# GELU's full result in the free half of its PSUM bank, and all block splits of w2 on DVE

## The chip, the cores and the metric

The kernel runs on 8 cores of one Trainium2 chip. Each core works alone on its own 256 rows of the input; no data passes between cores. The metric is the device time in microseconds of the slowest core, as the median of several runs. The engines of a core are called PE (TensorE, matmuls; PEld is its loading of weights), DVE (VectorE), ACT (ScalarE), POOL (GpSimd) and SP (SyncE, which issues the loads). Each runs its own instructions in the order in which they are written, and waits on semaphores for the others. SBUF is the working memory; PSUM, 8 banks of 512 fp32 columns on each of 128 partitions, takes what PE writes.

## The reference

A gated mixer and then a gated feed-forward network of six blocks, in fp32. The change is in the second part:

```
x = x + tanh(g_xattn) * mixer(ctx, ctx, layernorm(x), kernel, D)          # long convolution, 8 channels a head
x = x + tanh(g_ffn)   * ffn(layernorm(x))

def ffn(x):                                                               # 2048 rows of 512 in all
    for i in range(6):
        h = gelu(x @ W1[i].T + B1[i])                                     # hidden width 2048, exact GELU
        x = h @ W2[i].T + B2[i] + x
        if i < 5:
            x = layernorm(x) * LN_G[i] + LN_B[i]
    return x
```

## The kernel before

**Precision by splitting.** PE multiplies in a shorter format (fp32r) at full rate. To keep fp32 accuracy most operands are split into two parts, `hi`, the operand rounded to fp32r, and `lo`, the operand less `hi`, and a product is made of three matmuls: hi x hi, hi x lo, lo x hi. ACT makes the `hi` parts (it copies a tensor into fp32r), and DVE or POOL make the `lo` parts by a subtraction with two operands. So there are splits of the weights, `w_hi` (`split_hi`, L650) and `w_lo` (`split_lo`, L355), of the block's input, `xT_hi` (L682) and `xT_lo` (L930), and of the hidden layer, `h_hi` and `h_lo`.

**Tiles.** A core has two row halves, A and B, of 128 rows. The hidden width is cut into 16 tiles of 128. For a tile t, an *up* on PE makes 128 hidden values for its rows (in PSUM), ACT applies GELU, and a *down* for each row half adds the tile's part of the output to an accumulator bank (banks 7 and 0). The first tiles of a block (7 in block 0, 3 in the others) have an up for A and one for B, with unsplit fp32 weights (L530); the others have one up for both halves, BOTH, of 12 matmuls of 256 columns (L542 to L544). A down has 3 matmuls of 512 columns (L557 to L559). The weights of a pair of tiles are split together, 1024 columns, so a block has 8 splits of w2, called p = 0 to 7 (into `w_hi_a`, `w_lo_a` for p under 4, `w_hi_b`, `w_lo_b` otherwise), and 5 or 7 of w1 (`w_hi`, `w_lo`).

**GELU and its two results.** For each up, numbered n through the whole kernel, `gelu` on ACT reads the up's PSUM bank twice: once into `h_hi` (L662, rounded) and once into `h_full` (L663, fp32, in SBUF, in a ring of `H_SLOTS` = 5 slots). `hidden_lo` (L366) then forms `h_lo = h_full - h_hi`: on POOL for units of row half A (all of block 0's, and those with t > 0 elsewhere), on DVE for all others. The ups use two PSUM banks in turn, 2 and 3 (`H_BANKS`); an up waits until the GELU of the up two before it is done.

**The order of the work.** `steps(L)` lists what PE does in block L, by hand: the ups of A, those of B, then the ups of BOTH with one or two downs between (the down of tile t-1 for A, behind up t), then the last downs of B with the transposition (`turn`) of the next block's rows of A among them. `splits_behind` lists which weight splits ACT does behind which GELU; DVE follows the same list, and makes the `lo` part of an item in the same place if `split_engine` gives it the item. `split_engine` gives DVE all of w1 and the odd items of w2, and POOL the even items of w2 (and 2 of the 4 first splits of the kernel, ahead of block 0). POOL's own order in a block is: h_lo of A, the splits of w2 with p = 2 and 4, `residual` of A, p = 6, `residual` of B, p = 0 of the next block. `residual` (L765) makes what the block adds to its output, `xn * gamma + (beta + b2)`: L776 once a block, L777 and L778 for each row half, all 128x512; block 0 has one addition a half (L772), block 5 two more operations a half (L782, L783).

**Loads.** SP loads the weights in pieces of 1 MB (four tiles) into two buffers of each kind, and issues a load when the splits that read the buffer are done.

The splits behind the ups in blocks 1 to 5, by the list:

```
    LATER_SPLITS = {(B, 0): [("w1", 2)], (B, 1): [("w2", 2)], (BOTH, 3): [("w1", 3)],
                    (BOTH, 4): [("w2", 3), ("w2", 4)], (BOTH, 5): [("w1", 4)], (BOTH, 6): [("w1", 5), ("w2", 5)],
                    (BOTH, 7): [("w1", 6)], (BOTH, 8): [("w2", 6)], (BOTH, 9): [("w1", 7)], (BOTH, 10): [("w2", 7)]}
    NEXT_SPLITS = {(BOTH, 11): [("w2", 0)], (BOTH, 12): [("w2", 1)], (BOTH, 13): [("w1", 1)]}
```

Of the kernel before, what the change touches and what calls it, by code (L numbers as in the profile page):

```python
# [17 lines left out]
P = 128  # L18
F32 = mybir.dt.float32
F32R = mybir.dt.float32r  # L20
ALU = mybir.AluOpType
ACT = mybir.ActivationFunctionType
# [9 lines left out]
def flat(ap):  # L32
    return ap.rearrange("p a n -> p (a n)")


def mixer_mlp_kernel(nc, x, ctx_in, gates, taps, skip, w1, w2, bias1, bias2, gamma, beta, gamma_cols, beta_cols, out):
    NT, _, D = x.shape
    NL, NQ = w1.shape[0], w1.shape[1]
    HEADS = taps.shape[0]
# [16 lines left out]
    def plain(L):  # L56

        return 7 if L == 0 else 3

    LATE_DOWN = 6  # L60
    H_SLOTS = 5
# [39 lines left out]
    def units(L):  # L101
        return [(t, who) for what, t, who in steps(L) if what == "up"]

    up_no, down_no = {}, {}
# [13 lines left out]
    def cols(who):  # L118
        return slice(0, 2 * P) if who == BOTH else slice(who * P, (who + 1) * P)
# [18 lines left out]
    def split_engine(item):  # L138

        if item in EARLY_SPLITS:  # L140
            return "dve" if item[2] >= 2 else "pool"
        return "pool" if item[0] == "w2" and item[2] % 2 == 0 else "dve"

    hi_no, lo_no, w1_slot = {}, {}, {}
    lo_count = {"pool": 0, "dve": 0}
    for item in EARLY_SPLITS + [s for L in range(NL) for t, who in units(L) for s in splits_behind(L, t, who)]:
        hi_no[item] = len(hi_no) + 1
        lo_count[split_engine(item)] += 1
        lo_no[item] = lo_count[split_engine(item)]
        if item[0] == "w1":  # L150
            w1_slot[item] = len(w1_slot) % W1_SLOTS
# [3 lines left out]
    def lo_engine(L, t, who):  # L155
        return "pool" if who == A and (L == 0 or t > 0) else "dve"

    h_no, h_count = {}, {"pool": 0, "dve": 0}
# [4 lines left out]
            h_no[L, t, who] = h_count[e]  # L163
    unit_list = [(L, t, who) for L in range(NL) for t, who in units(L)]

    def unit_of(L, t, X):
        return (L, t, X) if t < plain(L) else (L, t, BOTH)

    with ExitStack() as ctx:
        def sb(name, shape, dt=F32, scope=ctx):  # L170
            return scope.enter_context(nc.sbuf_tensor(name, shape, dt))

        def sem(name):
            return ctx.enter_context(nc.semaphore(name))
# [7 lines left out]
        xT_lo = sb("xT_lo", [P, LC, 2 * P], F32R)  # L182
        h_hi = sb("h_hi", [P, NH, 2 * P], F32R)
        h_lo = sb("h_lo", [P, NH, 2 * P], F32R)
        h_full = sb("h_full", [P, H_SLOTS, 2 * P])
        y1 = sb("y1", [P, NT, D])
        base = sb("base", [P, NT, D])
        xn = sb("xn", [P, NT, D])
# [44 lines left out]
        def split_views(item):  # L233

            name, L, p = item
            raw = (w1_raw if name == "w1" else w2_raw)[:, (p // 2) % 2, (2 * p) % 4:(2 * p) % 4 + 2, :]
            if name == "w1":
                s = w1_slot[item]
                return raw, w1_hi[:, s], w1_lo[:, s]
            (hi, at), (lo, _) = w2_half("hi", 2 * p), w2_half("lo", 2 * p)  # L240
            return raw, hi[:, at:at + 2, :], lo[:, at:at + 2, :]

        ps = ctx.enter_context(nc.psum_tensor("ps", [P, 8, 512], F32))
        Y_BANK, C_BANK, Q_BANK, O_BANK, S_BANK = 0, 4, 5, 6, 7
        ps_o, ps_s = ps[:, O_BANK, :], ps[:, S_BANK, :]


        H_BANKS, T_BANK, T_BANK_DVE, ACC_BANKS = (Y_BANK + 2, Y_BANK + 3), O_BANK, C_BANK, (S_BANK, Y_BANK)

        def y_bank(unit):  # L250

# [35 lines left out]
        y_used = sem("y_used")  # L287
# [16 lines left out]
        gelu_done = sem("gelu_done")  # L304
        h_ready = {"pool": sem("h_ready_pool"), "dve": sem("h_ready_dve")}
# [14 lines left out]
        def norm_no(L, X):  # L320
            return 2 * L + X + 1
# [29 lines left out]
        def split_lo(eng, item):  # L351

            eng.wait_ge(w_hi_ready, hi_no[item])
            raw, hi, lo = split_views(item)
            eng.tensor_tensor(flat(lo), flat(raw), flat(hi).bitcast(F32), ALU.subtract  # L355
                              ).then_inc(w_lo_ready[split_engine(item)], 1)

        def wait_split(eng, item):
            eng.wait_ge(w_lo_ready[split_engine(item)], lo_no[item])

        def hidden_lo(eng, L, t, who):

            eng.wait_ge(gelu_done, up_no[L, t, who])
            n, c = up_no[L, t, who] - 1, cols(who)
            wide = c.stop - c.start
            eng.tensor_tensor(h_lo[:, t, c], h_full[:, n % H_SLOTS, 0:wide], h_hi[:, t, c].bitcast(F32), ALU.subtract  # L366
                              ).then_inc(h_ready[lo_engine(L, t, who)], 1)

        block = ctx.enter_context(nc.Block())
# [77 lines left out]
        def _(pe):  # L447
# [68 lines left out]
            def up(L, t, who):  # L516
                n = up_no[L, t, who]
                if n == 1:
                    pe.wait_ge(y_used, 4 * NT - 2)
                if n > 2:  # L520
                    pe.wait_ge(gelu_done, n - 2)
                bank = H_BANKS[n % 2]
                if who != BOTH:
                    pe.wait_ge(dma_w1[(t // 4) % 2], 16 * (2 * L + t // 8 + 1))
                    for c in range(LC):
                        if t == 0 and c < HALF:
                            pe.wait_ge(xT_act, HALF * (norm_no(L, who) - 1) + c + 1)
                        elif t == 0 and L:
                            pe.wait_ge(xT_dve, HALF * (norm_no(L, who) - 1 - NT) + c - HALF + 1)
                        last = pe.matmul(ps[:, bank, 0:P], w1_raw[:, (t // 4) % 2, t % 4, c * P:(c + 1) * P],  # L530
                                         xT_full[:, c, cols(who)], start=(c == 0), stop=(c == LC - 1))
                    last.then_inc(up_done, 1)
                    return
                item = ("w1", L, t // 2)
                wait_split(pe, item)
                if t == plain(L):
                    pe.wait_ge(xT_lo_ready, norm_no(L, B))
                acc_h = ps[:, bank, 0:2 * P]
                for c in range(LC):
                    cs = slice(c * P, (c + 1) * P)  # L540
                    hi, lo = w1_hi[:, w1_slot[item], t % 2, cs], w1_lo[:, w1_slot[item], t % 2, cs]
                    pe.matmul(acc_h, hi, xT_hi[:, c, :], start=(c == 0), stop=False)  # L542
                    pe.matmul(acc_h, hi, xT_lo[:, c, :], start=False, stop=False)  # L543
                    last = pe.matmul(acc_h, lo, xT_hi[:, c, :], start=False, stop=(c == LC - 1))  # L544
                last.then_inc(up_done, 1)
# [57 lines left out]
        def _(act):  # L603
# [48 lines left out]
            def gelu(L, t, who):  # L652

                n, c = up_no[L, t, who], cols(who)
                wide = c.stop - c.start
                act.wait_ge(up_done, n)
                if n > H_SLOTS:
                    old = unit_list[n - 1 - H_SLOTS]
                    act.wait_ge(h_ready[lo_engine(*old)], h_no[old])
                bias = b1[:, NH * L + t:NH * L + t + 1]  # L660
                source = ps[:, H_BANKS[n % 2], 0:wide]
                act.activation(h_hi[:, t, c], source, ACT.Gelu, bias=bias)  # L662
                act.activation(h_full[:, (n - 1) % H_SLOTS, 0:wide], source, ACT.Gelu, bias=bias  # L663
                               ).then_inc(gelu_done, 1)

            def rows_out(L, X):
# [59 lines left out]
        def _(pool):  # L726
# [20 lines left out]
            def variance_power(L, X):  # L747

                pool.wait_ge(stats2, norm_no(L, X))
                link(pool.tensor_scalar(var_eps[:], mv2[:, 1:2], EPS, None, ALU.add))  # L750
                pool.tensor_tensor(ln2[:, 0:1], var_eps[:], half_power[:], ALU.pow).then_inc(power_ready, 1)
# [53 lines left out]
            add_up(4)  # L805
            add_up(6)
            hidden_lo(pool, 0, 0, A)
            hidden_lo(pool, 0, 1, A)
            split_lo(pool, EARLY_SPLITS[1])
            for L in range(NL):  # L810
                K = plain(L)
                if L:
                    variance_power(L, B)
                for t in range(K):
                    if t >= (1 if L else 2):
                        hidden_lo(pool, L, t, A)
                    if L == 0 and t == 2:
                        variance_power(L, B)
                if L:
                    split_lo(pool, ("w2", L, 2))  # L820
                split_lo(pool, ("w2", L, 4))
                residual(L, A)
                split_lo(pool, ("w2", L, 6))
                residual(L, B)
                if L < NL - 1:
                    split_lo(pool, ("w2", L + 1, 0))
                    variance_power(L + 1, A)


# [235 lines left out]
```

## Time and profile before

| | |
|---|---|
| median of 3 runs | 369.72 us (367.64, 369.72, 370.04) |
| profiled execution: span of the slowest core, number 6 | 367.7 us |
| spans of the eight cores in it | 362.7 to 367.7 us |
| busy share of the span: PE, DVE, ACT, POOL | 88%, 70%, 54%, 43% |
| mixer, up to 54 us | 54.0 us |
| block 0, 54 to 104 us | 50.0 us |
| blocks 1 to 4, each | 52.2 us |
| block 5 with the end, from 312.8 us | 54.9 us |

The span runs from the first to the last instruction of the slowest core; the fastest of the three runs has 367.64 us, so the span is the time within a tenth of a microsecond. Times in the rows are microseconds from the span's start. A timeline row reads: start, duration, engine, line, operation, out<-in with the operation's size, number of instructions, and in brackets how long the engine had been idle and what ended that. Instructions that stand behind each other on one engine overlap by some 0.1 us in these rows.

### The profile page before, as it was taken

To read this page: it belongs to the slowest core of one execution; us is meant where nothing else is said; L and a number is where in the kernel's file an instruction comes from. 1 tells how busy PE (TensorE), PEld (TensorE's weight loads), DVE (VectorE), ACT (ScalarE), POOL (GpSimd) and SP (SyncE) were. 2 spreads that over 40 slices of the span, in tenths; PEclk is the share of its full clock that TensorE was granted. 3 is DMA by queue.
4 is the path that set the end of the run, shared out by engine and by line. 5 is a ranking of instruction groups with operands and counts; after the bars stand their busy time and mean duration, and the time that the engine had idled before them with its cause. 6 is when DMAs were issued, how large, how long until landed. Compare 5 with 4: busy or idle time off the path is not lost.

```text
span 367.7 us, 5556 instructions; the slowest of 8 cores (362.7 to 367.7 us)
## 1 busy us (share of the span) xinstructions
PE 324.5 (88%) x1984; PEld 283.2 (77%) x1984; DVE 256.5 (70%) x367; ACT 196.8 (54%) x380; POOL 157.3 (43%) x141
## 2 busy tenths in 40 slices
PE   4697859899999978999879999879999789998896
PEld 4484648788889877888768888768898778886794
DVE  3579987786467877467984578784678774679921
ACT  3064122948248674177674278653486751686430
POOL 3476644612022762025580236550228620259920
PEclk9599887999999999999999999999999999999999
DMA  7880032465933669207399127398036693063001
GB/s 161 299 253 11 1 114 72 168 240 180 223 122 123 222 233 319 107 2 211 134 319 267 71 101 234 123 316 229 3 122 223 228 284 146 0 208 136 3 0 59
DMA packets 11291, 57.59 MB, mean 157 GB/s; under 512 B 1792, under 2 KB 1792, under 8 KB 5120
## 3 DMA queue, kind: packets, MB, share of 16 engines
q1 hardware_dynamic: 11232, 57.22, 47.3%
q0 software_dynamic: 32, 0.00, 0.3%
q8 instruction: 17, 0.28, 0.3%
q14 instruction: 10, 0.08, 0.1%
HBM read 56.70 MB, written 0.52 MB: 156 GB/s over the span
## 4 chain that ended last, share of the span: by engine, by line
PE 50%; DVE 34%; ACT 6%; issue 4%; DMA 3%; POOL 1%; ACTq 0%; POOLq 0%; DVEq 0%
DVE h_lo L366 15%; DVE w_lo L355 10%; PE ps L557 10%; PE ps L559 8%; PE ps L558 8%; PE ps L530 7%; PE ps L542 4%; PE ps L544 4%; PE ps L543 4%; DVE w_lo_b L355 3%; PE ps L489 3%; DMA skip_sb<-skip 3%; ACT h_full L663 3%; DVE summed L876 2%; ACT w_hi_a L650 1%
## 5 line engine op out<-in xcount | busy, mean ns | idle before, releaser
L366 DVE TENSOR_TENSOR h_lo<-h_full,h_hi 128x256 fp32r<-128x256 f32 (+1 forms) x101 | 81.6, 815 | 44.9 <-ACT h_full L663 44.9
L662 ACT ACTIVATE h_hi<-ps,b 128x256 fp32r<-128x256 f32 (+1 forms) x118 | 51.4, 435 | 89.4 <-PE ps L544 65.8
L542 PE MATMUL ps<-xT_hi,w_hi 128*128 128x256 f32 x296 | 82.5, 279 | 0.0
L543 PE MATMUL ps<-xT_lo,w_hi 128*128 128x256 f32 x296 | 82.3, 278 | 0.0
L544 PE MATMUL ps<-xT_hi,w_lo 128*128 128x256 f32 x296 | 82.2, 278 | 0.0
L355 DVE TENSOR_TENSOR w_lo<-w_raw,w_hi 128x1024 fp32r<-128x1024 f32 x40 | 64.8, 1620 | 7.5 <-ACT w_hi L650 7.5
L543 PEld LDWEIGHTS ps<-xT_lo,w_hi 128*128 128x128 f32 x296 | 55.8, 189 | 3.1
L542 PEld LDWEIGHTS ps<-xT_hi,w_hi 128*128 128x128 f32 x296 | 55.6, 188 | 3.3
L544 PEld LDWEIGHTS ps<-xT_hi,w_lo 128*128 128x128 f32 x296 | 55.6, 188 | 0.0
L557 PE MATMUL ps<-w_hi_a,h_hi 128*128 128x512 f32 x96 | 41.9, 437 | 10.5 <-DVE h_lo L366 10.4
L663 ACT ACTIVATE h_full<-ps,b 128x256 f32<-128x256 f32 (+1 forms) x118 | 50.8, 431 | 0.0
L557 PE MATMUL ps<-w_hi_b,h_hi 128*128 128x512 f32 x96 | 39.1, 408 | 12.6 <-DVE h_lo L366 12.6
L355 POOL TENSOR_TENSOR w_lo_a<-w_raw,w_hi_a 128x1024 fp32r<-128x1024 f32 x12 | 29.3, 2444 | 44.6 <-ACT w_hi_a L650 44.6
L530 PEld LDWEIGHTS ps<-xT_full,w_raw 128*128 128x128 f32 x352 | 44.4, 198 | 3.7 <-issue 1.7
L355 POOL TENSOR_TENSOR w_lo_b<-w_raw,w_hi_b 128x1024 fp32r<-128x1024 f32 x12 | 29.7, 2472 | 38.5 <-ACT w_hi_b L650 38.5
L530 PE MATMUL ps<-xT_full,w_raw 128*128 128x128 f32 x352 | 45.7, 287 | 0.4 <-DVE prod L868 0.4
L650 ACT ACTIVATE w_hi<-w_raw 128x1024 fp32r<-128x1024 f32 x40 | 42.4, 1060 | 0.3 <-DMA w_raw<-w 0.3
L750 POOL TENSOR_SCALAR var_eps<-mv 128x1 f32<-128x1 f32 x12 | 3.5, 291 | 90.3 <-DVE mv L909 90.3
L558 PE MATMUL ps<-w_lo_a,h_hi 128*128 128x512 f32 x96 | 38.0, 396 | 0.0
L559 PE MATMUL ps<-w_hi_a,h_lo 128*128 128x512 f32 x96 | 38.0, 396 | 0.0
L559 PE MATMUL ps<-w_hi_b,h_lo 128*128 128x512 f32 x96 | 37.8, 393 | 0.0
L558 PE MATMUL ps<-w_lo_b,h_hi 128*128 128x512 f32 x96 | 37.6, 391 | 0.0
(91 smaller groups left out, 476.3 us busy)
## 6 DMA issues: line engine op xcount, KB each, us to landing
w_raw<-w SPq DMA_DIRECT2D x48, 1024.0 KB, 6.8
vec_b<-bias SPq DMA_DIRECT2D x6, 256.0 KB, 10.8
vec_gamma<-gamma SPq DMA_DIRECT2D x5, 256.0 KB, 8.3
vec_beta<-beta SPq DMA_DIRECT2D x5, 256.0 KB, 9.2
lags<-taps SPq DMA_DIRECT2D x4, 256.0 KB, 9.6
ca<-ctx_in SPq DMA_DIRECT2D x2, 256.0 KB, 6.4
y<-x SPq DMA_DIRECT2D x2, 256.0 KB, 8.6
mixed_out<-base SPq DMA_DIRECT2D x2, 256.0 KB, 2.1
```

The source lines that it names most:

```text
L355: eng.tensor_tensor(flat(lo), flat(raw), flat(hi).bitcast(F32), ALU.subtract).then_inc(w_lo_ready[split_engine(item)], 1)
L366: eng.tensor_tensor(h_lo[:, t, c], h_full[:, n % H_SLOTS, 0:wide], h_hi[:, t, c].bitcast(F32), ALU.subtract).then_inc(h_ready[lo_engine(L, ...
L530: last = pe.matmul(ps[:, bank, 0:P], w1_raw[:, (t // 4) % 2, t % 4, c * P:(c + 1) * P], xT_full[:, c, cols(who)], start=(c == 0), stop=(c ...
L542: pe.matmul(acc_h, hi, xT_hi[:, c, :], start=(c == 0), stop=False)
L543: pe.matmul(acc_h, hi, xT_lo[:, c, :], start=False, stop=False)
L544: last = pe.matmul(acc_h, lo, xT_hi[:, c, :], start=False, stop=(c == LC - 1))
L557: pe.matmul(acc, h_hi[:, t, rows], hi, start=(t == 0), stop=False)
L558: pe.matmul(acc, h_hi[:, t, rows], lo, start=False, stop=False)
L559: pe.matmul(acc, h_lo[:, t, rows], hi, start=False, stop=(t == NH - 1)).then_inc(down_done, 1)
L650: act.activation(flat(hi), flat(raw), ACT.Copy).then_inc(w_hi_ready, 1)
L662: act.activation(h_hi[:, t, c], source, ACT.Gelu, bias=bias)
L663: act.activation(h_full[:, (n - 1) % H_SLOTS, 0:wide], source, ACT.Gelu, bias=bias).then_inc(gelu_done, 1)
```

## The change

GELU's full result goes to the free half of the PSUM bank from which it is read: an up uses columns 0 to 255 of its bank, and ACT now writes columns 256 to 511 of the same bank instead of `h_full`, for all units whose h_lo is made by DVE. DVE's `hidden_lo` reads its first operand there. For the units of POOL, which keeps `h_full`, nothing changes but the slot's number. As a bank is now in use until its h_lo is done, the ups rotate through four banks (1, 5, 2, 3) from the second group of block 0 on, and an up waits for the h_lo of the up that used the bank before (or for its GELU, if that h_lo is POOL's). ACT no longer waits for a slot of `h_full`, except for POOL's units. And `split_engine` gives all items but two of the four first ones to DVE, so that POOL has no splits in the blocks.

```
-        return "pool" if item[0] == "w2" and item[2] % 2 == 0 else "dve"
+        return "dve"
...
+    def in_sbuf(L, t, who):
+        return lo_engine(L, t, who) == "pool"
+    def h_bank(n):
+        return (2, 3)[n % 2] if n <= plain(0) else (1, 5, 2, 3)[n % 4]
+    def bank_before(n):
+        return next((m for m in range(n - 1, 0, -1) if h_bank(m) == h_bank(n)), None)
...
         def hidden_lo(eng, L, t, who):
             eng.wait_ge(gelu_done, up_no[L, t, who])
...
-            eng.tensor_tensor(h_lo[:, t, c], h_full[:, n % H_SLOTS, 0:wide], h_hi[:, t, c].bitcast(F32), ALU.subtract
+            if in_sbuf(L, t, who):
+                full = h_full[:, (h_no[L, t, who] - 1) % H_SLOTS, :]
+            else:
+                full = ps[:, h_bank(n), 2 * P:2 * P + wide]
+            eng.tensor_tensor(h_lo[:, t, c], full, h_hi[:, t, c].bitcast(F32), ALU.subtract
...
             def up(L, t, who):
-                if n > 2:
-                    pe.wait_ge(gelu_done, n - 2)
-                bank = H_BANKS[n % 2]
+                old = bank_before(n)
+                if old and in_sbuf(*unit_list[old - 1]):
+                    pe.wait_ge(gelu_done, old)
+                elif old:
+                    pe.wait_ge(h_ready["dve"], h_no[unit_list[old - 1]])
+                elif n > 2:
+                    pe.wait_ge(y_used, 4 * NT)
+                bank = h_bank(n)
...
             def gelu(L, t, who):
-                if n > H_SLOTS:
-                    old = unit_list[n - 1 - H_SLOTS]
-                    act.wait_ge(h_ready[lo_engine(*old)], h_no[old])
...
-                act.activation(h_full[:, (n - 1) % H_SLOTS, 0:wide], source, ACT.Gelu, bias=bias
+                act.activation(into, source, ACT.Gelu, bias=bias
                                ).then_inc(gelu_done, 1)
...
-                if L:
-                    split_lo(pool, ("w2", L, 2))
-                split_lo(pool, ("w2", L, 4))
                 residual(L, A)
-                split_lo(pool, ("w2", L, 6))
                 residual(L, B)
                 if L < NL - 1:
-                    split_lo(pool, ("w2", L + 1, 0))
                     variance_power(L + 1, A)
```

On POOL, the head of block 1 (blocks 2 to 4 are alike) stood like this before, from the h_lo of rows A on:

```order
L366 TENSOR_TENSOR h_lo<-h_full,h_hi 128x128 [waits gelu_done] x2
L355 TENSOR_TENSOR w2_lo_a<-w2_raw,w2_hi_a 128x1024 [waits w_hi_ready]
L355 TENSOR_TENSOR w2_lo_b<-w2_raw,w2_hi_b 128x1024 [waits w_hi_ready]
L776 TENSOR_TENSOR vec_beta<-vec_beta,vec_b2 128x512 [waits dma_vec,xn_ready]
L777 TENSOR_TENSOR base<-xn,vec_gamma 128x512 [waits pool_chain]
L778 TENSOR_TENSOR base<-base,vec_beta 128x512 [waits pool_chain]
L355 TENSOR_TENSOR w2_lo_b<-w2_raw,w2_hi_b 128x1024 [waits w_hi_ready]
L777 TENSOR_TENSOR base<-xn,vec_gamma 128x512 [waits xn_ready]
L778 TENSOR_TENSOR base<-base,vec_beta 128x512 [waits pool_chain]
L355 TENSOR_TENSOR w2_lo_a<-w2_raw,w2_hi_a 128x1024 [waits w_hi_ready]
```

and stands so with the change:

```order
L382 TENSOR_TENSOR h_lo<-h_full,h_hi 128x128 [waits gelu_done] x2
L800 TENSOR_TENSOR vec_beta<-vec_beta,vec_b2 128x512 [waits dma_vec,xn_ready]
L801 TENSOR_TENSOR base<-xn,vec_gamma 128x512 [waits pool_chain]
L802 TENSOR_TENSOR base<-base,vec_beta 128x512 [waits pool_chain]
L801 TENSOR_TENSOR base<-xn,vec_gamma 128x512 [waits xn_ready]
L802 TENSOR_TENSOR base<-base,vec_beta 128x512 [waits pool_chain]
```

The four splits are gone, and the five additions of `residual` follow the h_lo of A directly; they no longer stand behind instructions that wait for ACT.

On DVE, the same head of block 1, from the xT_lo of both row halves to the splits behind tile 4, before:

```order
L930 TENSOR_TENSOR xT_lo<-xT_full,xT_hi 128x4x128 [waits xT_hi_ready] x2
L366 TENSOR_TENSOR h_lo<-h_full,h_hi 128x128 [waits gelu_done]
L355 TENSOR_TENSOR w_lo<-w_raw,w_hi 128x1024 [waits w_hi_ready]
L366 TENSOR_TENSOR h_lo<-h_full,h_hi 128x128 [waits gelu_done] x2
L366 TENSOR_TENSOR h_lo<-h_full,h_hi 128x256 [waits gelu_done]
L355 TENSOR_TENSOR w_lo<-w_raw,w_hi 128x1024 [waits w_hi_ready]
L366 TENSOR_TENSOR h_lo<-h_full,h_hi 128x256 [waits gelu_done]
L355 TENSOR_TENSOR w_lo_a<-w_raw,w_hi_a 128x1024 [waits w_hi_ready]
```

and with the change (`ps` is PSUM):

```order
L949 TENSOR_TENSOR xT_lo<-xT_full,xT_hi 128x4x128 [waits xT_hi_ready] x2
L382 TENSOR_TENSOR h_lo<-ps,h_hi 128x128 [waits gelu_done]
L367 TENSOR_TENSOR w_lo<-w_raw,w_hi 128x1024 [waits w_hi_ready]
L382 TENSOR_TENSOR h_lo<-ps,h_hi 128x128 [waits gelu_done]
L367 TENSOR_TENSOR w_lo_a<-w_raw,w_hi_a 128x1024 [waits w_hi_ready]
L382 TENSOR_TENSOR h_lo<-ps,h_hi 128x128 [waits gelu_done]
L382 TENSOR_TENSOR h_lo<-ps,h_hi 128x256 [waits gelu_done]
L367 TENSOR_TENSOR w_lo<-w_raw,w_hi 128x1024 [waits w_hi_ready]
L382 TENSOR_TENSOR h_lo<-ps,h_hi 128x256 [waits gelu_done]
L367 TENSOR_TENSOR w_lo_a<-w_raw,w_hi_a 128x1024 [waits w_hi_ready]
L367 TENSOR_TENSOR w_lo_b<-w_raw,w_hi_b 128x1024 [waits w_hi_ready]
```

The split of w2 with p = 2 now stands ahead of B's last h_lo and tile 3's, and p = 4 behind tile 4 together with p = 3. The other two moved splits stand behind tiles 8 and 11, where DVE had none.

## Rows read from the trace of the kernel before

**Rows 1.** The page, part 2: granted TensorE clock in 40 slices of 9.2 us.

```profile
PEclk9599887999999999999999999999999999999999
```

**Rows 2.** Table by stretch: length, each engine's busy time, clock, DMA share.

```profile
core 6: us, PE busy (x) PEld busy (x) DVE busy (x) ACT busy (x) POOL busy (x), PEclk, DMA share, GB/s
77.00:88.00 11.00, 11.00 (x78) 10.11 (x77) 7.61 (x11) 7.60 (x14) 0.00 (x0) 1.00 0.53 192
178.00:194.00 16.00, 12.59 (x82) 11.21 (x83) 13.49 (x13) 10.23 (x17) 9.66 (x5) 1.00 0.58 202
```

**Rows 3.** Waits, whole run: us in total, times, longest.

```profile
PE ps L557 <- DVE h_lo L366: 23.0, 28, 2.3
```

**Rows 4.** Waits of PE in block 2, 156.2 to 208.4 us.

```profile
PE ps L557 <- DVE h_lo L366: 4.1, 5, 1.3
```

**Rows 5.** Chain of waits in block 2: start, us, what.

```profile
187.97 1.41 DVE h_lo L366
...
190.52 2.52 DVE h_lo L366
```

**Rows 6.** Timeline of PE at four of its waits for h_lo.

```profile
74.25 0.47 PE L557 MATMUL ps<-w_hi_a,h_hi 128*128 128x512 f32 x1 [2.32 <-DVE h_lo L366]
...
90.88 0.47 PE L557 MATMUL ps<-w_hi_b,h_hi 128*128 128x512 f32 x1 [0.59 <-DVE h_lo L366]
...
168.87 0.47 PE L557 MATMUL ps<-w_hi_a,h_hi 128*128 128x512 f32 x1 [0.17 <-DVE h_lo L366]
...
191.57 0.28 PE L544 MATMUL ps<-xT_hi,w_lo 128*128 128x256 f32 x1
193.18 0.47 PE L557 MATMUL ps<-w_hi_b,h_hi 128*128 128x512 f32 x1 [1.33 <-DVE h_lo L366]
193.49 0.39 PE L558 MATMUL ps<-w_lo_b,h_hi 128*128 128x512 f32 x1
193.72 0.40 PE L559 MATMUL ps<-w_hi_b,h_lo 128*128 128x512 f32 x1
```

**Rows 7.** Timeline of DVE in the mixer.

```profile
24.72 0.42 DVE L861 TENSOR_TENSOR prod<-ps,qT 128x256 f32<-128x256 f32 x1
...
32.19 2.29 DVE L884 TENSOR_TENSOR mixT<-summed 128x48 f32<-128x48 f32 x4
```

**Rows 8.** Timeline of POOL in the mixer.

```profile
24.37 0.94 POOL L761 TENSOR_TENSOR halves<-halves 128x352 f32<-128x352 f32 x1
...
31.70 2.35 POOL L355 TENSOR_TENSOR w_lo_a<-w_raw,w_hi_a 128x1024 fp32r<-128x1024 f32 x1
```

**Rows 9.** Timeline of DVE at the head of block 2.

```profile
161.55 0.68 DVE L930 TENSOR_TENSOR xT_lo<-xT_full,xT_hi 128x512 fp32r<-128x512 f32 x1
162.40 0.69 DVE L930 TENSOR_TENSOR xT_lo<-xT_full,xT_hi 128x512 fp32r<-128x512 f32 x1 [0.17 <-ACT xT_hi L682]
...
164.33 1.22 DVE L355 TENSOR_TENSOR w_lo<-w_raw,w_hi 128x1024 fp32r<-128x1024 f32 x1 [0.65 <-ACT w_hi L650]
...
166.31 2.42 DVE L366 TENSOR_TENSOR h_lo<-h_full,h_hi 128x128 fp32r<-128x128 f32 x2 [0.55 <-ACT h_full L663]
...
169.79 0.41 DVE L366 TENSOR_TENSOR h_lo<-h_full,h_hi 128x256 fp32r<-128x256 f32 x1
...
174.25 2.32 DVE L355 TENSOR_TENSOR w_lo<-w_raw,w_hi 128x1024 fp32r<-128x1024 f32 x1
176.49 1.51 DVE L366 TENSOR_TENSOR h_lo<-h_full,h_hi 128x256 fp32r<-128x256 f32 x1
```

**Rows 10.** Timeline of POOL in the same stretch.

```profile
159.71 0.65 POOL L366 TENSOR_TENSOR h_lo<-h_full,h_hi 128x128 fp32r<-128x128 f32 x1 [0.36 <-ACT h_full L663]
...
174.01 1.48 POOL L776 TENSOR_TENSOR vec_beta<-vec_beta,vec_b 128x512 f32<-128x512 f32 x1
175.57 2.15 POOL L777 TENSOR_TENSOR base<-xn,vec_gamma 128x512 f32<-128x512 f32 x1
```

**Rows 11.** Timeline of ACT: a step of block 0, and tile 3 of block 2.

```profile
86.18 0.47 ACT L662 ACTIVATE h_hi<-ps,b 128x256 fp32r<-128x256 f32 x1 [0.28 <-PE ps L544]
...
167.05 0.47 ACT L663 ACTIVATE h_full<-ps,b 128x256 f32<-128x256 f32 x1
```

More of the change, by code:

```diff
@@ L184, in mixer_mlp_kernel @@
         h_lo = sb("h_lo", [P, NH, 2 * P], F32R)
-        h_full = sb("h_full", [P, H_SLOTS, 2 * P])
+        h_full = sb("h_full", [P, H_SLOTS, P])
         y1 = sb("y1", [P, NT, D])
@@ L245, in mixer_mlp_kernel @@
         ps_o, ps_s = ps[:, O_BANK, :], ps[:, S_BANK, :]
-        H_BANKS, T_BANK, T_BANK_DVE, ACC_BANKS = (Y_BANK + 2, Y_BANK + 3), O_BANK, C_BANK, (S_BANK, Y_BANK)
+        T_BANK, T_BANK_DVE, ACC_BANKS = O_BANK, C_BANK, (S_BANK, Y_BANK)
         def y_bank(unit):
@@ L363, in hidden_lo @@
             eng.wait_ge(gelu_done, up_no[L, t, who])
-            n, c = up_no[L, t, who] - 1, cols(who)
+            n, c = up_no[L, t, who], cols(who)
             wide = c.stop - c.start
-            eng.tensor_tensor(h_lo[:, t, c], h_full[:, n % H_SLOTS, 0:wide], h_hi[:, t, c].bitcast(F32), ALU.subtract
+            if in_sbuf(L, t, who):
[3 more added lines that the diff above has]
+            eng.tensor_tensor(h_lo[:, t, c], full, h_hi[:, t, c].bitcast(F32), ALU.subtract
                               ).then_inc(h_ready[lo_engine(L, t, who)], 1)
@@ L656, in gelu @@
                 act.wait_ge(up_done, n)
-                if n > H_SLOTS:
-                    old = unit_list[n - 1 - H_SLOTS]
-                    act.wait_ge(h_ready[lo_engine(*old)], h_no[old])
                 bias = b1[:, NH * L + t:NH * L + t + 1]
-                source = ps[:, H_BANKS[n % 2], 0:wide]
+                source = ps[:, h_bank(n), 0:wide]
+                into = ps[:, h_bank(n), 2 * P:2 * P + wide]
+                if in_sbuf(L, t, who):
+                    k = h_no[L, t, who]
+                    if k > H_SLOTS:
+                        act.wait_ge(h_ready["pool"], k - H_SLOTS)
+                    into = h_full[:, (k - 1) % H_SLOTS, :]
                 act.activation(h_hi[:, t, c], source, ACT.Gelu, bias=bias)
-                act.activation(h_full[:, (n - 1) % H_SLOTS, 0:wide], source, ACT.Gelu, bias=bias
+                act.activation(into, source, ACT.Gelu, bias=bias
                                ).then_inc(gelu_done, 1)
```

## The prediction

> **What bounds the kernel now.** I read the granted clock first: after the first tenths of the span it is 9 or more in every slice [rows 1], so from block 1 on a longer stretch means waiting and not a slower TensorE. Then the table by stretch: in 77 to 88 us, inside block 0, PE is busy for 11.00 of 11.00 us while POOL does nothing; in 178 to 194 us, inside block 2, it is busy for 12.59 of 16.00 us while POOL works for 9.66 us [rows 2]. The list of waits names what PE lacks: over the whole run L557, the first matmul of a down, waits 28 times for DVE's h_lo, 23.0 us of idle time [rows 3]; in block 2 alone 5 times, 4.1 us [rows 4]. Blocks 1 to 4 repeat each other.
>
> The chain of waits says why h_lo is late: it takes 1.41 to 2.52 us of the path [rows 5], against 0.41 us undisturbed [rows 9]. The timelines of DVE and POOL, side by side, show the mechanism. POOL's add at 174.01 us ends at 175.49; the DVE split that began at 174.25 ends at 176.57, 1.08 us after it; POOL's next, begun at 175.57, ends at 177.72, 1.15 us after that; the h_lo begun at 176.49 ends at 178.00, 0.28 us after that [rows 9, 10]. So the two take turns: whoever comes second stands until the first is done. That does not hold for every DVE instruction. The product at 24.72 us reads one operand from PSUM; it took 0.42 us with POOL's addition of 24.37 to 25.31 us around it, while four 48-column folds from SBUF took 2.29 us under POOL's split of 31.70 us [rows 7, 8].
>
> A wait costs more than its idle time. In block 2 an up ends with a matmul that starts at 191.57 us; the next should start about 0.115 us later (half of the 0.23 us between 193.49 and 193.72, since it has half the columns; an estimate), starts at 193.18, and its successor 0.31 instead of 0.23 us after it [rows 6]. That is 1.50 + 0.08 us for 1.33 us listed, 0.25 us more. With 28 waits: 23.0 + 28 x 0.25 = **30.0 us**. For shorter gaps of block 0 that the list puts elsewhere I add 0.5 us, an estimate: 30.5 us is all that can come back.
>
> **h_lo from PSUM.** DVE's 101 h_lo now have one operand in SBUF and one in PSUM, as the products have. I take 0.42 us for 256 columns, from the product [rows 7], against 0.41 us undisturbed today [rows 9]: nothing added, and no turn of POOL's to wait for. The Trainium skill (VectorE: DVE Perf Modes, "The TRN2 errata") gives a VectorE instruction 120 cycles of fixed cost with a PSUM source and 58 without, at 0.96 GHz; by that each h_lo would be 0.065 us longer (an estimate), and the sum some 0.7 us smaller, for two of them in a row at five heads of blocks. The rows, 0.42 against 0.41 us, do not bear it out.
>
> **GELU into its own bank.** No row shows ACT writing to PSUM. Today's second GELU, 256 columns into SBUF, takes 0.47 us [rows 11], the nearest row, and I take that. Below, half as long would gain nothing, since the stall that I find left (below) hangs on a split and not on a GELU; above, twice as long is priced with the rivals.
>
> **22 splits of w2 from POOL to DVE.** Each costs DVE 1.22 us [rows 9] and takes away from POOL an instruction of 2.35 us [rows 8], behind which DVE stood. From block 1 on DVE then has 15 splits and 13 wide h_lo, 15 x 1.22 + 13 x 0.41 = 23.6 us, besides the norm, in a block of some 48: no bound by its sum. By the step: an up is 12 x 0.115 = 1.38 us, a down 3 x 0.23 = 0.69. With one down to an up PE needs 2.07 us; DVE needs 0.41 + 1.22, ACT 2.07 less the 0.28 us that it waits [rows 11], and 77 to 88 us is this very regime, one split behind most ups and no POOL, with PE at 100% [rows 2]. With two downs, 2.76 us, two of the four ups carry two splits: 0.41 + 2 x 1.22 = 2.85 us, and the next up, with one split, gives it back. That is the cover; where it failed it would cost 0.1 us each.
>
> **POOL's additions move forward.** This is what the change costs. With no splits between them, the five additions of `residual` (L776 to L778) run right after POOL's last h_lo, which ends at 160.36 us [rows 10], into the head of the block, where xT_lo is awaited. Walked through with the turns of above (POOL ends 1.15 us after DVE, alone it takes 1.3; DVE needs its own time less 0.13 us after POOL): L776 until 161.66; xT_lo of A, begun at 161.55, until 162.22; L777 until 163.37; xT_lo of B, ready at 162.40, until 163.93 instead of 163.09; the up that reads it starts at about 165.1, so nothing is lost. L778 until 165.08; the split of 164.33 until 166.16; row B's L777 until 167.31; the moved split of w2 until 168.39; the last addition until 169.54 [starts from rows 9]. The h_lo of B go between without a turn. Tile 3's h_lo, whose GELU is done at 167.52 [rows 11], stands behind the moved split and B's last h_lo and ends at about 168.97; today that group ends at 168.73 [rows 9]. So down 3 of A starts at 169.1 instead of 168.87 [rows 6]: this stall, 0.17 listed and 0.42 in all, grows to 0.66 us, and down 1 of B may add 0.06. What stays is 0.72 us a block. After one more turn DVE has POOL behind it, and I find no further stall.
>
> **The sum.** Blocks 1 to 4: 4.1 + 5 x 0.25 - 0.72 = 4.63 us each, 18.5. Block 0: the waits of 2.32 us at 74.25 and 0.59 us at 90.88 [rows 6], 2 x 0.25, and the 0.5 us, 3.9; its two additions end before its first h_lo of B. Block 5: of the 23.0 us idle, 23.0 - 2.9 - 4 x 4.1 = 3.7 in 28 - 2 - 20 = 6 waits, so 3.7 + 1.5; its nine additions last longer but meet splits only, 0.6 off: 4.6. Together **27.0 us**. The profiled span, 367.7 us, becomes 340.7. The three runs give 367.64 to 370.04, so a run's time is its slowest core's span with nothing around it that matters; the median, 369.7, is 2.0 above this span, and the forecast is 369.7 - 27.0 = **342.7 us**.
>
> New waits: an up now waits on PE for the h_lo four units back where it waited for the GELU two back; behind it stands all of PE's queue. Tile 4's up, at about 167.2, needs row B's first h_lo, done by 164.3 in the walk, and later ones have four steps of 2 us: free. ACT no longer waits for a slot. SP's loads wait for DVE's splits alone; in the walk the split of 168.65 or so ends some 0.8 us later than today, all after it end earlier.
>
> **The rivals.** *The additions on the path.* My walk lets DVE and POOL alternate, with gaps of 0.1 us deciding. If POOL wins one more turn ahead of tile 3, each block from 1 to 5 loses another 1.15 to 1.48 us, say 1.3: 6.5 us, 349 us; two turns, 356. For it: the heads are crowded, five additions in 9 us. Against: POOL's additions hang on each other, and each asks anew.
>
> *The change doesn't do what it says*: an h_lo with an operand in PSUM still stands behind POOL. Then the additions hit the h_lo of row B and tile 3 as well, one or two more turns a block: 349 to 356 us. Against it are the products [rows 7].
>
> *Slower than before:* ACT reading and writing one bank is slow. Its place is the step of 2.07 us, where a GELU pair may lengthen by 0.28 us before it pushes the next [rows 11]. The 74 wide tiles (9 in block 0, 13 in each other) each lose what is over that. At 0.94 us, twice today's, that is 0.19 x 74 = 14 us: 357. The gain of 27 is gone at 0.28 + 27/74 = 0.64 us longer, a GELU of 1.11 us; at 1.25 us the kernel would take (0.78 - 0.28) x 74 - 27 = 10 us more than before, 380. Nothing in the trace points to it. The Trainium skill (ScalarE: Activation LUTs, "Step-by-step: what each stage is for") calls PSUM the faster destination for ScalarE; by that this rival has no chance, which no row here shows.
>
> **How the numbers follow.** The forecast has 0.72, the additions 0.17 (two thirds of it with one turn), the h_lo still blocked 0.04, slow ACT writes 0.05 (0.03 of it slower than before), loads too late or the like 0.02. The low end is every stall gone from the fastest run: 367.64 - 30.5 = 337. The high end takes in one more turn and the spread of the runs: 351. Under 1% (3.7 us) is about what a measurement of this kernel cannot tell from no change; faster by more 0.95, within 0.02, slower 0.03.
>
> **What would show it.** PE's waits for h_lo fall from 28 to about one short one in each block from 1 to 5, ahead of down 3 of A; h_lo of 256 columns has a mean near 0.42 us, none above 0.6; blocks 1 to 4 take about 47.6 us; the splits that still take over 2 us lie in the first 15 us of a block. A block above 49 us makes the additions right; GELUs into PSUM of over 0.6 us the slow writes; PE waiting for w_lo, or ACT for w_raw, is what I have not seen.

## The result and the profile after

The kernel with the change takes 343.54 us (median of 4 runs, 342.52 to 344.51); the kernel before takes 369.88 us in the runs taken together with it. The ratio is 0.9308, with a 95% interval of 0.9272 to 0.9344: 26 us less. Now and then an execution falls into a slower state, in which the cores of one die show a lower granted clock (374.52 us, once among the four of before); here and below a median is over all executions, a ratio over the others alone. The forecast was 342.7 us. The span of the slowest core in the profiled execution went from 367.7 to 340.6 us, by 27.1; the sum of the terms was 27.0.

The granted clock has low slices at the start and is 9 or more from there on, as in [rows 1]; in 50 to 60 us, within block 0, its mean is 0.66 of full speed on the slowest core of either profile:

```profile
PEclk9599795999999999999999999999999999999999
```

So the stretches can be compared. The table by stretch, for the second part of block 2 (as far behind the block's start as the second row of [rows 2]) and for the whole of block 2:

```profile
core 0: us, PE busy (x) PEld busy (x) DVE busy (x) ACT busy (x) POOL busy (x), PEclk, DMA share, GB/s
...
169.00:185.00 16.00, 16.00 (x115) 14.92 (x114) 12.20 (x17) 13.18 (x23) 0.00 (x0) 1.00 0.79 271
147.20:194.70 47.50, 47.24 (x310) 42.22 (x309) 34.22 (x52) 31.26 (x59) 11.71 (x11) 1.00 0.58 194
```

PE is now busy for 16.00 of 16.00 us where it was busy for 12.59, and POOL, which worked for 9.66 us in that stretch, does nothing in it. What PE still waits for in the blocks stands in the list of waits (us in total, times, longest), to be laid beside [rows 3]:

```profile
PE ps L578 <- DVE h_lo L382: 1.6, 5, 0.6
```

28 waits of 23.0 us have become 5 of 1.6 us, one in each block from 1 to 5. The timeline of PE shows the one of block 2, the timelines of DVE and of POOL what leads to it:

```profile
159.63 0.28 PE L565 MATMUL ps<-xT_hi,w_lo 128*128 128x256 f32 x1
160.17 0.47 PE L578 MATMUL ps<-w_hi_a,h_hi 128*128 128x512 f32 x1 [0.26 <-DVE h_lo L382]
```

```profile
155.46 1.80 DVE L367 TENSOR_TENSOR w_lo<-w_raw,w_hi 128x1024 fp32r<-128x1024 f32 x1 [0.23 <-ACT w_hi L671]
157.18 0.28 DVE L382 TENSOR_TENSOR h_lo<-ps,h_hi 128x128 fp32r<-128x128 f32 x1
157.38 2.11 DVE L367 TENSOR_TENSOR w_lo_a<-w_raw,w_hi_a 128x1024 fp32r<-128x1024 f32 x1
159.41 0.61 DVE L382 TENSOR_TENSOR h_lo<-ps,h_hi 128x128 fp32r<-128x128 f32 x2
```

```profile
151.44 1.28 POOL L800 TENSOR_TENSOR vec_beta<-vec_beta,vec_b 128x512 f32<-128x512 f32 x1
152.80 1.68 POOL L801 TENSOR_TENSOR base<-xn,vec_gamma 128x512 f32<-128x512 f32 x1
154.56 1.61 POOL L802 TENSOR_TENSOR base<-base,vec_beta 128x512 f32<-128x512 f32 x1
156.13 2.27 POOL L801 TENSOR_TENSOR base<-xn,vec_gamma 128x512 f32<-128x512 f32 x1
158.48 2.15 POOL L802 TENSOR_TENSOR base<-base,vec_beta 128x512 f32<-128x512 f32 x1
```

The h_lo of 157.18 us takes 0.28 us in the middle of POOL's addition of 156.13 to 158.40 us, while the split behind it ends 1.09 us after that addition's end. So the operand in PSUM takes the h_lo out of the turns, and the splits are still in them; the h_lo ahead of down 3 of A is late only because it stands behind such a split. The groups of instructions (busy us, mean ns of one), of after and then of before, show it over the whole run:

```profile
L687 ACT ACTIVATE ps<-ps,b 128x256 f32<-128x256 f32 x74 | 32.6, 440 | 0.0
L382 DVE TENSOR_TENSOR h_lo<-ps,h_hi 128x256 fp32r<-128x256 f32 x74 | 30.9, 418 | 21.8 <-ACT ps L687 21.8
```

```profile
L366 DVE TENSOR_TENSOR h_lo<-h_full,h_hi 128x256 fp32r<-128x256 f32 x74 | 61.4, 833 | 38.0 <-ACT h_full L663 38.0
L663 ACT ACTIVATE h_full<-ps,b 128x256 f32<-128x256 f32 x74 | 34.5, 467 | 0.0
```

The 74 wide h_lo take 0.42 us instead of 0.83, and the longest of them 0.43. GELU into PSUM takes 0.44 us instead of 0.47 into SBUF.

Measured from a block's first up to the next block's first, blocks 1 to 4 take 47.5 us each (52.2 before).

### The profile page after: what moved, and what is told of

Same layout as the page of the kernel before. It is cut to its first block, busy times and chain, and to the rows that moved or that the text cites. A ratio compares the mean times of both kernels' runs of the same rounds, so it can differ in the third digit from the quotient of the medians.

```text
span 340.6 us, 5455 instructions; the slowest of 8 cores (333.8 to 340.6 us)
## 1 busy us (share of the span) xinstructions
PE 318.8 (94%) x1984; PEld 281.1 (83%) x1984; DVE 238.5 (70%) x389; ACT 196.4 (58%) x380; POOL 104.6 (31%) x119
## 4 chain that ended last, share of the span: by engine, by line
PE 77%; DVE 13%; DMA 3%; issue 2%; ACT 2%; POOL 1%; POOLq 0%; DVEq 0%; ACTq 0%
PE ps L578 13%; PE ps L580 12%; PE ps L579 12%; PE ps L551 9%; PE ps L563 9%; PE ps L564 9%; PE ps L565 9%; PE ps L505 3%; DVE w_lo_a L367 3%; DMA skip_sb<-skip 3%; DVE summed L895 2%; DVE w_lo L367 2%; PE ps L529 1%; ACT w_hi L671 1%; DVE prod L880 1%
## 5 line engine op out<-in xcount | busy, mean ns | idle before, releaser
L367 DVE TENSOR_TENSOR w_lo<-w_raw,w_hi 128x1024 fp32r<-128x1024 f32 x40 | 55.4, 1385 | 12.0 <-ACT w_hi L671 11.4
L382 DVE TENSOR_TENSOR h_lo<-ps,h_hi 128x256 fp32r<-128x256 f32 (+1 forms) x101 | 38.0, 380 | 22.6 <-ACT ps L687 22.6
L551 PEld LDWEIGHTS ps<-xT_full,w_raw 128*128 128x128 f32 x352 | 43.6, 198 | 3.6 <-issue 1.7
L551 PE MATMUL ps<-xT_full,w_raw 128*128 128x128 f32 x352 | 44.7, 284 | 0.4 <-DVE prod L887 0.4
L687 ACT ACTIVATE ps<-ps,b 128x256 f32<-128x256 f32 (+1 forms) x101 | 41.9, 415 | 0.0
L578 PE MATMUL ps<-w_hi_b,h_hi 128*128 128x512 f32 x96 | 38.1, 397 | 0.0
L367 DVE TENSOR_TENSOR w_lo_a<-w_raw,w_hi_a 128x1024 fp32r<-128x1024 f32 x22 | 31.1, 1413 | 5.4 <-ACT w_hi_a L671 5.4
L367 DVE TENSOR_TENSOR w_lo_b<-w_raw,w_hi_b 128x1024 fp32r<-128x1024 f32 x24 | 30.4, 1268 | 6.1 <-ACT w_hi_b L671 6.0
```

The source lines that it names most:

```text
L382: eng.tensor_tensor(h_lo[:, t, c], full, h_hi[:, t, c].bitcast(F32), ALU.subtract).then_inc(h_ready[lo_engine(L, t, who)], 1)
L578: pe.matmul(acc, h_hi[:, t, rows], hi, start=(t == 0), stop=False)
L687: act.activation(into, source, ACT.Gelu, bias=bias).then_inc(gelu_done, 1)
```

## The experiments

Each ran against the kernel before on one chip; a block's time is from its first up to the next block's, in the profile of the slowest core. The first four ran together, and so did the last three.

### The PSUM half alone

From the whole change, the splits of w2 go back to POOL:

```
-        return "dve"
+        return "pool" if item[0] == "w2" and item[2] % 2 == 0 else "dve"
...
+                if L:
+                    split_lo(pool, ("w2", L, 2))
+                split_lo(pool, ("w2", L, 4))
                 residual(L, A)
+                split_lo(pool, ("w2", L, 6))
                 residual(L, B)
                 if L < NL - 1:
+                    split_lo(pool, ("w2", L + 1, 0))
```

Expected: 

> The PSUM half of the change alone: GELU's full result in its bank, four banks, but the even splits of w2 stay on POOL. My theory: an h_lo with an operand in PSUM takes no turns with POOL, so all wide h_lo take 0.42 us even while POOL works, and only stand behind late splits (1.1 us late at most). The waits of before in block 2 (0.17, 0.68, 0.70, 1.23 and 1.33 us) each lose about 1.1 us: blocks of 47.5 to 48.5 us, 344 to 349 us, I take 346. Rival, that h_lo still stands behind POOL: h_lo of 1.4 to 1.5 us, blocks of about 52 us, 365 to 370 us.

Measured: 348.49 us, 0.9418 of before (0.9373 to 0.9462), in the range and 2.5 us above the 346 that I took; blocks 1 to 4 of 48.2 us. DVE and POOL at the middle of block 2, and PE's two waits there:

```profile
170.77 2.33 DVE L367 TENSOR_TENSOR w_lo_b<-w_raw,w_hi_b 128x1024 fp32r<-128x1024 f32 x1
173.03 0.41 DVE L382 TENSOR_TENSOR h_lo<-ps,h_hi 128x256 fp32r<-128x256 f32 x1
173.36 1.97 DVE L367 TENSOR_TENSOR w_lo<-w_raw,w_hi 128x1024 fp32r<-128x1024 f32 x1
```

```profile
169.83 2.19 POOL L801 TENSOR_TENSOR base<-xn,vec_gamma 128x512 f32<-128x512 f32 x1
172.10 2.15 POOL L802 TENSOR_TENSOR base<-base,vec_beta 128x512 f32<-128x512 f32 x1
```

```profile
173.58 0.47 PE L578 MATMUL ps<-w_hi_a,h_hi 128*128 128x512 f32 x1 [0.21 <-DVE h_lo L382]
180.50 0.47 PE L578 MATMUL ps<-w_hi_b,h_hi 128*128 128x512 f32 x1 [0.27 <-DVE h_lo L382]
```

The h_lo of 173.03 us runs for 0.41 us inside POOL's addition of 172.10 to 174.25, and over the whole run the 74 wide h_lo have a mean of 0.419 us, with POOL's splits back. So the immunity of the h_lo does not come from POOL having less to do; the rival (still 1.4 us) is out. Nor does the half gain by freeing ACT from the slots of h_full: in the kernel before, ACT has no wait for an h_lo on any core. What stays is the h_lo's place in the queue behind splits of 2 us and more.

### The splits alone

From the kernel before, all splits of the blocks go to DVE, and h_full stays in SBUF:

```
-        return "pool" if item[0] == "w2" and item[2] % 2 == 0 else "dve"
+        return "dve"
...
-                if L:
-                    split_lo(pool, ("w2", L, 2))
-                split_lo(pool, ("w2", L, 4))
                 residual(L, A)
-                split_lo(pool, ("w2", L, 6))
                 residual(L, B)
                 if L < NL - 1:
-                    split_lo(pool, ("w2", L + 1, 0))
```

Expected: 

> The other half alone: all splits of the blocks on DVE, h_full in SBUF as before, two banks. My theory: POOL works only in the head of a block, where its additions now make h_lo of B and of tile 3 take turns too; the wait ahead of down 3 of A grows from 0.43 us with the whole change to some 2.2, blocks 1 to 4 take 49 to 49.5 us, the kernel 350 to 354 us. Rival, that the operand in PSUM is worth nothing once POOL has no splits: blocks of 47.5 us, 343 to 345 us.

Measured: 352.09 us, 0.9543 of before (0.9498 to 0.9587); blocks 1 to 4 of 49.4 us. DVE and POOL at the head of block 2, and what PE waits for there:

```profile
156.48 1.35 DVE L366 TENSOR_TENSOR h_lo<-h_full,h_hi 128x128 fp32r<-128x128 f32 x1
157.76 2.31 DVE L355 TENSOR_TENSOR w_lo<-w_raw,w_hi 128x1024 fp32r<-128x1024 f32 x1
159.99 1.35 DVE L366 TENSOR_TENSOR h_lo<-h_full,h_hi 128x128 fp32r<-128x128 f32 x1
```

```profile
156.08 1.60 POOL L778 TENSOR_TENSOR base<-base,vec_beta 128x512 f32<-128x512 f32 x1
157.64 1.34 POOL L777 TENSOR_TENSOR base<-xn,vec_gamma 128x512 f32<-128x512 f32 x1
159.06 2.13 POOL L778 TENSOR_TENSOR base<-base,vec_beta 128x512 f32<-128x512 f32 x1
```

```profile
157.98 0.47 PE L557 MATMUL ps<-w_hi_a,h_hi 128*128 128x512 f32 x1 [0.76 <-DVE h_lo L366]
161.48 0.47 PE L557 MATMUL ps<-w_hi_a,h_hi 128*128 128x512 f32 x1 [1.20 <-DVE h_lo L366]
```

With the operand in SBUF the same narrow h_lo takes 1.35 us instead of 0.28, in the same neighbourhood. The loss sits in two waits where I had one of some 2.2 us. The two halves overlap: alone they take 4.0 and 2.8 us off a block of 52.2, together 4.7. Alone they add up to 6.8 us; so some 2 us of a block's waits go with either half. The reason is probably that PE has time in hand for one delay where the other is gone; no run shows that by itself.

### Two banks instead of four

```
-        return (2, 3)[n % 2] if n <= plain(0) else (1, 5, 2, 3)[n % 4]
+        return (2, 3)[n % 2]
```

Expected: 

> The whole change, but the ups stay on the two banks 2 and 3, so an up waits for the h_lo two units back instead of four. My theory: nothing in the steps of 2.07 us (the h_lo is done about 2.0 us after its up, the next user of the bank comes after 2.76 us), but in the head of each block the ups of tiles 3 and 4 wait for B's h_lo behind splits, 1.4 us a block: blocks of 48.9 us, 350 us. Rival, that the rotation is worth nothing: 343 to 344 us, no waits of an up for h_lo.

Measured: 350.0 us, 0.947 of before (0.9438 to 0.9502); blocks 1 to 4 of 48.7 us. The list of waits has two new lines, one for the unsplit ups and one for the ups of BOTH, and the timeline places them in the head of block 2:

```profile
PE ps L551 <- DVE h_lo L382: 3.1, 6, 0.6
PE ps L563 <- DVE h_lo L382: 1.8, 5, 0.4
```

```profile
159.09 1.16 PE L551 MATMUL ps<-xT_full,w_raw 128*128 128x128 f32 x8 [0.57 <-DVE h_lo L382]
...
161.30 0.39 PE L563 MATMUL ps<-xT_hi,w_hi 128*128 128x256 f32 x1 [0.36 <-DVE h_lo L382]
```

The steps in the rest of the block have no such wait, but the rotation is worth 1.2 us in each head. The ups that wait are those of B's tile 2 and of tile 3, one unit earlier than I had said: each stands for the h_lo two units back, and that behind a split.

### POOL's additions later, spread out

From the whole change; each of the five additions waits for another split on DVE (behind tiles 5, 7, 9, 11 and 13):

```
+                    wait_split(pool, ("w1", L, 4))
                     link(pool.tensor_tensor(vec_beta[:], vec_beta[:], vec_b2[:], ALU.add))
+                wait_split(pool, ("w1", L, 6) if X == A else ("w2", L + 1, 0) if L < NL - 1 else ("w2", L, 7))
                 link(pool.tensor_tensor(into, xn[:, X, :], vec_gamma[:], ALU.mult))
+                wait_split(pool, ("w1", L, 7) if X == A else ("w1", L + 1, 1) if L < NL - 1 else ("w2", L, 7))
                 last = pool.tensor_tensor(into, into, vec_beta[:], ALU.add)
```

Expected: 

> The whole change, and POOL's additions in blocks 1 to 5 wait for splits on DVE, so that one runs behind tile 5, 7, 9, 11 and 13 each (in block 5 the last ones behind tile 10). My theory: the waits of 0.43 us ahead of down 3 of A, 0.8 in block 5, go, since no split of the head takes turns with POOL; an addition of 1.3 us in a step of 2.07 makes the next split some 0.4 us late, which is less than the 0.5 us that the h_lo behind it has, so no new waits: blocks 1 to 4 of 47.1 us, 2.0 to 2.6 us less than the whole change, 341 us. Rival, that every second step now loses what a turn costs (0.3 to 1 us each, five in a block): blocks of 48.5 us and more, 349 us or over.

Measured: 340.3 us, 0.9212 of before (0.9176 to 0.9248); blocks 1 to 4 of 47.0 us. An addition of POOL, and the split of DVE that meets it, with the h_lo behind:

```profile
177.37 1.29 POOL L805 TENSOR_TENSOR base<-base,vec_beta 128x512 f32<-128x512 f32 x1 [3.57 <-DVE w_lo L367]
```

```profile
178.07 1.67 DVE L367 TENSOR_TENSOR w_lo_b<-w_raw,w_hi_b 128x1024 fp32r<-128x1024 f32 x1 [0.51 <-ACT w_hi_b L671]
179.67 0.41 DVE L382 TENSOR_TENSOR h_lo<-ps,h_hi 128x256 fp32r<-128x256 f32 x1
```

The split is 0.44 us late (1.67 for 1.23). The h_lo behind it has 0.5 us in hand: in the step before, undisturbed, h_lo is done at 177.57 us and its down starts at 178.13. So on the slowest core PE has no wait for h_lo left. What does wait there, once, is the first up of BOTH in block 0, 1.6 us for a w_lo: ACT had stood 2.67 us for the load of the weights. The row of ACT, and that of PE:

```profile
73.72 1.06 ACT L671 ACTIVATE w_hi<-w_raw 128x1024 fp32r<-128x1024 f32 x1 [2.67 <-DMA w_raw<-w]
```

```profile
76.19 0.35 PE L563 MATMUL ps<-xT_hi,w_hi 128*128 128x256 f32 x1 [1.60 <-DVE w_lo L367]
```

Three cores of eight have such a wait here, of 1.3 to 1.8 us; with the whole change one had it, for 0.9 us, and before none, though ACT stood up to 1.8 us for such a load there too. It is the next bound in block 0 on some cores, and it is the wait that the prediction had named as not seen.

### The same additions behind one gate

From the last kernel: one wait, for the split behind tile 7, instead of five.

```
-                    wait_split(pool, ("w1", L, 4))
+                    wait_split(pool, ("w1", L, 6))
...
-                wait_split(pool, ("w1", L, 6) if X == A else ("w2", L + 1, 0) if L < NL - 1 else ("w2", L, 7))
...
-                wait_split(pool, ("w1", L, 7) if X == A else ("w1", L + 1, 1) if L < NL - 1 else ("w2", L, 7))
```

Expected: 

> As the kernel with the later additions, but all of POOL's additions of a block wait for one split only, that behind tile 7, and then run one after the other. My theory: an addition then stands in every turn of DVE's splits, each split ends up to 1.08 us after an addition and the next addition 1.15 us after that, so splits get later by about 0.15 us each, from 0.4 to 0.95 us, and the h_lo behind the third and later ones pass the 0.5 us of cover: waits of 0.1 to 0.5 us in a block, blocks of 47.3 to 47.6 us, 342 to 344 us, no better than the whole change. Rival, that leaving the head is all that counts: 47.0 us and 340 us.

Measured: 345.33 us, 0.9332 of before (0.9302 to 0.9362); blocks 1 to 4 of 48.1 us. Additions and splits in block 2, and PE's wait:

```profile
172.28 1.29 POOL L801 TENSOR_TENSOR vec_beta<-vec_beta,vec_b 128x512 f32<-128x512 f32 x1 [19.90 <-DVE w_lo L367]
173.66 1.29 POOL L802 TENSOR_TENSOR base<-xn,vec_gamma 128x512 f32<-128x512 f32 x1
175.03 2.14 POOL L803 TENSOR_TENSOR base<-base,vec_beta 128x512 f32<-128x512 f32 x1
177.13 2.27 POOL L802 TENSOR_TENSOR base<-xn,vec_gamma 128x512 f32<-128x512 f32 x1
```

```profile
173.69 2.34 DVE L367 TENSOR_TENSOR w_lo_b<-w_raw,w_hi_b 128x1024 fp32r<-128x1024 f32 x1 [0.55 <-ACT w_hi_b L671]
175.96 0.41 DVE L382 TENSOR_TENSOR h_lo<-ps,h_hi 128x256 fp32r<-128x256 f32 x1
176.29 1.97 DVE L367 TENSOR_TENSOR w_lo<-w_raw,w_hi 128x1024 fp32r<-128x1024 f32 x1
...
178.51 1.97 DVE L367 TENSOR_TENSOR w_lo_b<-w_raw,w_hi_b 128x1024 fp32r<-128x1024 f32 x1
```

```profile
176.51 0.47 PE L578 MATMUL ps<-w_hi_b,h_hi 128*128 128x512 f32 x1 [0.55 <-DVE h_lo L382]
```

The direction is as expected, the size is not: 1.1 us a block against the spread additions, where I had 0.3 to 0.6, and a time above my 342 to 344 us. I had the first addition meet a split, to end 0.4 us late; it ended at 173.57, between two splits, and the second began at 173.66, 0.03 us ahead of the split, which so lost a whole turn at once (2.34 for 1.23). From there on each split starts some 2.22 us after the one before (176.29, 178.51, 180.74, 182.97), and the downs on PE follow at that pace (176.51, 178.73, 180.96, 183.20) instead of 2.07. The wait of 0.55 us and the slower steps behind it make up the 1.1 us. So leaving the crowded head is not enough: a row of additions costs more in the middle of a block than in its head.

### The whole change and the spread additions again, side by side

Expected of the whole change: 

> The whole change again, on the same chip as the two others of this group, for a direct comparison: 343 to 344 us, blocks 1 to 4 of 47.5 us by every theory.

Expected of the spread additions: 

> The kernel with the later, spread additions again, on the same chip: 340 to 341 us and blocks of 47.0 us if the 3 us against the whole change are real; within 1 us of it if they were the chip's or the run's.

Measured: 342.86 us, 0.9269 of before (0.924 to 0.9297), with blocks of 47.5 us, and 340.11 us, 0.9195 (0.9163 to 0.9228), with blocks of 47.0 us. The intervals don't overlap. The spread additions are the fastest version, 2.8 us or 0.8% below the whole change; four blocks at 0.5 us and block 5 at 0.9 (47.55 to 46.67) make 2.9. Block 1 of its profile shows what is left there:

```profile
100.25:147.25 47.00, 47.00 (x310) 42.19 (x309) 32.74 (x52) 31.26 (x59) 9.27 (x11) 1.00 0.56 182
```

PE is busy for 47.00 of 47.00 us: nothing of the waits of before is left to win in such a block.

## Why the prediction came out right, and the steps whose sizes were off

- **All that can come back, 30.5 us.** 28 waits and 23.0 us became 5 and 1.6; 21.4 us of idle time and 23 x 0.25 us are 27.2, against 27.1 measured on the span. So the price of a wait beyond its idle time, 0.25 us, holds on average. For one block the floor is now measured: 52.2 - 47.0 = 5.2 us, where 4.1 + 5 x 0.25 gave 5.35.
- **h_lo from PSUM, 0.42 us, no turns.** 0.418 us over 74 of them, and 0.41 inside an addition of POOL in the PSUM half. The Trainium skill's larger fixed cost for a PSUM source (VectorE: DVE Perf Modes, "The TRN2 errata") would have made it 0.065 us longer than the 0.41 of [rows 9] (an estimate); the 0.418 us does not show it.
- **GELU into its own bank, 0.47 us.** It takes 0.44, while the first GELU of the pair, into SBUF as before, keeps its 0.47 (474 and 476 ns on average); the rival of slow writes is out. The Trainium skill calls PSUM the faster destination for ScalarE (ScalarE: Activation LUTs, "Step-by-step: what each stage is for"); these 0.03 us agree.
- **22 splits covered on DVE.** From 169 to 185 us PE never waits, with one or two splits behind its ups, each of 1.2 us.
- **The additions in the head.** The walk gave the first split there 1.83 us and let the second end 2.23 us after it; it took 1.80 us (155.46 to 157.26), and the second ended 2.23 us later (159.49). The wait, foreseen at 0.66 us in all and 0.06 more at another down, is 0.50: 0.54 us between starts instead of about 0.115, and the matmul behind 0.30 us later (160.17 to 160.47) instead of 0.23. Taking the additions away from there gives back the same 0.5 us a block, so the term of 0.72 was 0.2 too large. With it the block came out at 47.6 us instead of 47.5. The rival of one or two more turns did not occur.
- **Block 5, 4.6 us, is the step that missed.** It gained 4.2 (51.8 to 47.6). I had written that its nine additions "last longer but meet splits only, 0.6 off", with splits of over 2 us in a block's first 15 us alone. But its additions run on to 311 us, 21 us into the block; a split that started at 305.86 and took 2.32 us, behind such an addition, made PE wait at 308.66 for 0.64 us, 0.88 in all by the reckoning above. So the additions cost this block 0.9 us and not 0.6:

```profile
304.93 2.16 POOL L802 TENSOR_TENSOR base<-base,vec_beta 128x512 f32<-128x512 f32 x1
```

```profile
305.86 2.32 DVE L367 TENSOR_TENSOR w_lo_b<-w_raw,w_hi_b 128x1024 fp32r<-128x1024 f32 x1
308.10 0.41 DVE L382 TENSOR_TENSOR h_lo<-ps,h_hi 128x256 fp32r<-128x256 f32 x1
```

```profile
308.66 0.47 PE L578 MATMUL ps<-w_hi_a,h_hi 128*128 128x512 f32 x1 [0.64 <-DVE h_lo L382]
```

- **Block 0, 3.9 us.** Between the slowest cores of the two profiles it is 4.1, from 60.2 to 56.1 us from its first up to block 1's, with the end of the mixer in it, but over the eight cores it takes 53.0 to 57.0 us after and 59.0 to 60.2 before. The cores differ in their clock: in 50 to 60 us its granted mean runs from 0.66 to 0.83 before and to 1.00 after, where the core with 1.00 has the 53.0 us. The cores with 0.66 to 0.68 there take 59.7 to 60.2 us before (three) and 55.8 to 56.4 after (four), 3.9 us less on average, the term itself. Its parts, and the 0.5 us for shorter gaps among them, no run tests one by one.
- **The total.** Blocks 1 to 4 gained 18.7 us where the sum had 18.5, block 0 4.1 for 3.9 and block 5 4.2 for 4.6; errors of both signs cancel, so that the total agrees to 0.1 us is partly luck. The medians of the runs, 0.8 us above the forecast, agree less closely.
- **New waits, free.** With four banks they are; with two they would have cost 1.2 us a block. This step rested on the number of banks more than the prediction said.

## What to carry to other kernels

Where two engines take turns on one memory, look for an operand that can live in another: here one operand of two, moved from SBUF to PSUM, took the short, urgent instruction out of the turns (0.42 us instead of 0.83), while the long ones could stay in. Work taken off a queue lets what stands behind it move forward, so walk through where it lands; the additions that moved into the head here cost 0.5 us a block until they were spread. Spread such work, one piece to a gap that is nearly as long as it is; in a row it sets the pace for both engines.

## What the runs showed of the hardware that I had not expected

Coming just ahead or just behind decides who pays for a turn, and how much. A split that came 0.03 us after the start of an addition of 1.29 us took 2.34 us (173.69, one gate), one that came 0.70 us after such a start 1.67 (178.07, spread): both end 1.08 us after the addition. In block 2 of the whole change DVE's xT_lo came 0.13 us ahead of POOL's addition of 152.80 us; it took its own 0.68 us, and the addition 1.68 instead of 1.29:

```profile
152.67 0.68 DVE L949 TENSOR_TENSOR xT_lo<-xT_full,xT_hi 128x512 fp32r<-128x512 f32 x1
```

And a row of additions and splits does not run apart by itself: both engines settle into one pace, with one gate 2.22 us a step, for as long as the row lasts.
